# A recommendation tower's embedding lookup and dot interaction: twelve tables found by matmuls, 66 gathers, one PSUM ring of three banks

**Trace summary.** One profiled execution on the slowest core, in us unless ns is written; L12 is line 12 of the kernel. 1 busy time (PEld: TensorE's weight loads), 2 busy tenths in 40 slices (PEclk: granted clock), 3 DMA queues, 4 the chain that ended last, 5 costly groups with the idle time before them and its releaser, 6 DMA issues.

```text
span 169.6 us, 3361 instructions
## 1 busy us (share of the span) xinstructions
PE 104.7 (62%) x1500; PEld 85.1 (50%) x1500; DVE 56.5 (33%) x68; ACT 61.8 (36%) x90; POOL 76.3 (45%) x81
## 2 busy tenths in 40 slices
PE   6899999964210110000265968981966965797685
PEld 5677777752110000000244856981864955596583
DVE  5599999992000000000001296940031002200310
ACT  3299998680000000000020273504237512763132
POOL 4777787777777777774053057772000000000000
PEclk9999999996555555555555599998799999999999
DMA  3997655349732121211001001221000000000000
GB/s 103 239 241 176 164 163 166 107 117 282 216 90 50 46 62 46 54 54 46 0 15 50 0 15 46 56 58 33 4 4 0 0 4 4 0 4 4 4 4 0
DMA packets 5196, 11.57 MB, mean 68 GB/s; under 512 B 1841, under 2 KB 2353, under 8 KB 5181
## 3 DMA queue, kind: packets, MB, share of 16 engines
q1 hardware_dynamic: 2812, 6.49, 13.8%
q0 software_dynamic: 2368, 4.85, 11.5%
HBM read 11.34 MB, written 0.00 MB: 67 GB/s over the span
## 4 chain that ended last, share of the span: by engine, by line
PE 52%; issue 32%; ACT 9%; another core or an unknown queue 3%; DVE 2%; POOL 0%; DVEq 0%; POOLq 0%
PE turn_ps L384 16%; PE gram_ps L414 11%; PE chain L446 7%; PE gram_ps L384 5%; ACT rowsT L590 4%; PE turn_ps L397 3%; PE turn_ps L355 3%; PE ids_ps L349 2%; PE chain L462 2%; DVE gram L523 2%; ACT high L545 1%; PE chain L345 1%; ACT h2T L612 1%; ACT pairs L599 1%
## 5 line engine op out<-in xcount | busy, mean ns | idle before, releaser
L323 POOL DMA_INDIRECT rows<-tbl,ids_sb x74 | 75.5, 1020 | 40.5 <-issue 21.3
L414 PE MATMUL gram_ps<-rowsT 128*27 128x27 f32 x1024 | 20.1, 201 | 48.7 <-issue 47.0
L414 PEld LDWEIGHTS gram_ps<-rowsT 128*27 128x27 f32 x1024 | 15.4, 111 | 53.9 <-issue 51.9
L590 ACT COPY rowsT<-turn_ps 128x512 f32<-128x512 f32 (+2 forms) x18 | 19.1, 1086 | 54.8 <-PE turn_ps L397 54.8
L503 DVE TENSOR_TENSOR marks<-ids_ps,row_no 125x1024 fp32r<-125x1024 f32 (+1 forms) x34 | 35.3, 1088 | 6.1 <-PE ids_ps L349 6.1
L523 DVE STREAM_TRANSPOSE gram<-gram_ps 128x864 f32<-128x864 f32 x4 | 4.3, 1082 | 89.8 <-PE gram_ps L414 89.8
L384 PE MATMUL turn_ps<-marks,high 125*128 125x384 f32 (+2 forms) x64 | 25.6, 405 | 2.9 <-ACT rowsT L590 1.6
L384 PE MATMUL turn_ps<-marks,low 125*128 125x384 f32 (+2 forms) x64 | 24.0, 380 | 0.0
L446 PE MATMUL chain<-zT,w_sb 128*128 128x128 f32 (+1 forms) x96 | 13.6, 298 | 4.8 <-ACT h1T L606 4.1
L384 PEld LDWEIGHTS turn_ps<-marks,high 125*128 125x128 f32 x64 | 13.4, 209 | 6.2 <-issue 3.0
L446 PEld LDWEIGHTS chain<-zT,w_sb 128*128 128x128 f32 (+1 forms) x96 | 12.6, 208 | 5.3 <-ACT h1T L606 4.3
(11 more groups left out here) (38 smaller groups left out, 78.1 us busy)
## 6 DMA issues: line engine op xcount, KB each, us to landing
raw<-tbl SPq DMA_DIRECT2D x10, 448.0 KB
rows<-tbl,ids_sb POOLq DMA_INDIRECT x74
raw<-tbl SPq DMA_DIRECT2D x10, 52.0 KB
w_sb<-w SPq DMA_DIRECT2D x2, 256.0 KB
w_sb<-w SPq DMA_DIRECT2D x1, 512.0 KB
w_sb<-w SPq DMA_DIRECT2D x1, 222.0 KB
ids_sb<-ids SPq DMA_DIRECT2D x1, 37.0 KB, 1.9
zT<-denseT SPq DMA_DIRECT2D x1, 32.0 KB
```

Source lines behind the costliest of these rows:

```text
L323: nc.gpsimd.indirect_dma_start(out=rows[0:n, i % ROW_BUFS, s, :], out_offset=None, in_=tables[PLACES[s]], in_offset=bass.IndirectOffsetOnA ...
L414: last = nc.tensor.matmul(gram_ps[s * STRIP:s * STRIP + F, g, 0:F], places, places, start=True, stop=True)
L590: nc.scalar.copy(rowsT_f[:, group[0]:group[-1] + 1, b0:b0 + n], src.rearrange("p (f b) -> p f b", b=n)).then_inc(taken, 1)
```

**Timings so far.**

| what | value |
|---|---|
| time, median of 3 | 171.53 us |
| profiled execution, its own time | 171.36 us |
| span of its profile | 169.6 us |
| TensorE matmuls | 104.7 us busy, 62% |
| TensorE weight loads | 85.1 us, 50% |
| VectorE | 56.5 us, 33% |
| ScalarE | 61.8 us, 36% |
| GpSimd | 76.3 us, 45% |
| chain that ended last | PE 52%, issue 32%, ACT 9% |
| mean granted TensorE clock | 0.819 of full |

**Task.**

```python
e = jnp.stack([tbl_0[ids[:, 0]], tbl_1[ids[:, 1]],
...
               tbl_26[ids[:, 26]]], axis=1)                 # 512 x 27 x 128
dot_products = jnp.einsum('bnd,bmd->bnm', inputs, inputs)
r, c = np.tril_indices(num_feas, k=-1)
flat_interactions = dot_products[:, c, r]                   # 512 x 351
...
h = jnp.concatenate([z, dense_ctx], axis=1)                 # 512 x 367
h = jnp.maximum(h @ W_top1 + b_top1, 0.0)                   # 512 wide
h = jnp.maximum(h @ W_top2 + b_top2, 0.0)                   # 256 wide
y = h @ W_top3
```

**Change tried.** Twelve tables are found by matmuls, among them two of 1250 rows in ten chunks, and 66 rows-of-tiles are gathered. Each find is in two halves. ScalarE makes the last marks of every table, from a PSUM bank of its own. Finds, turns, pairs and all layers share a ring of three PSUM banks (five until the first gram, whose banks are then free). ScalarE's copies of turns write with the features innermost, at a pitch of 28 rather than 27. A gram is issued in one piece. The order of the steps is a written list. The picking of pairs is in three parts, two on VectorE. The first layer's weights are loaded between the tables, not behind them. The warming matmuls ahead of the first and last gram are gone; there are 8 and 6 at the start rather than 4 and 5.

```diff
-ROWS, ROWS_EACH = 1000, 8
-TP = ROWS // ROWS_EACH
+TP = 125
 TP_EVEN = TP // 16 * 16
 
 
-FOUND = [(1, 0), (2, 0), (8, 0), (12, 0), (15, 0), (17, 128), (18, 128), (22, 128), (23, 128), (25, 256)]
-JOBS = [(s0, B - s0) for _, s0 in FOUND]
+FOUND = [(1, 0, 8), (2, 0, 8), (8, 0, 8), (12, 0, 8), (15, 0, 8), (17, 0, 8),
+         (18, 128, 8), (22, 128, 8), (23, 128, 8), (25, 128, 8), (0, 128, 10), (3, 128, 10)]
+JOBS = [(s0, B - s0) for _, s0, _ in FOUND]
+CHUNKS = [c for _, _, c in FOUND]
+MOST = max(CHUNKS)
...
-HELPED = 4
-BY_ACT = [u for u in UNITS if u[0] < HELPED and u[2] == ROWS_EACH]
+UNITS = [(j, c, c + chunks(n)) for j, (_, n) in enumerate(JOBS) for c in range(0, CHUNKS[j], chunks(n))]
+
+
+def units_of(j):
+    return [u for u in UNITS if u[0] == j]
+
+
+
+HALF = [units_of(j)[(len(units_of(j)) + 1) // 2][1] for j in range(len(JOBS))]
+
+
+def chunks_in(j, h):
+    return (0, HALF[j]) if h == 0 else (HALF[j], CHUNKS[j])
+
+
+def units_in(j, h):
+    return [u for u in units_of(j) if (u[1] >= HALF[j]) == bool(h)]
+
+
+HELPED = 12
+BY_ACT = [u for u in UNITS if u[0] < HELPED and u[2] == CHUNKS[u[0]]]
...
+F_PITCH = -(-F // PER_BANK) * PER_BANK
 GROUPS = [[range(g, min(g + PER_BANK, ng)) for g in range(0, ng, PER_BANK)] for ng in N_GATHERED]
-TURN_BANKS = 2
+RING_BANKS = 3
...
-WARM_ROWS = 6
-WARM = 5
-WARM_FIRST = 4
-WARM_SECOND = 5
+MIDDLE = EARLY + (F - EARLY) // 2
+
+
+WARM_FIRST = 8
+WARM_SECOND = 6
+GRAM_PARTS = 1
+
+
+ORDER = """
+find 0 0, find 0 1, find 1 0, find 1 1, find 2 0, find 2 1, turn 0 0, find 3 0, find 3 1, turn 0 1
+find 4 0, find 4 1, find 5 0, turn 0 2, turn 0 3, turn 0 4, turn 0 5, find 5 1, find 6 0, find 6 1
+find 7 0, turn 1 0, turn 1 1, find 7 1, gram 0 0, turn 1 2, find 8 0, find 8 1, find 9 0, pairs 0 0
+find 9 1, find 10 0, turn 1 3, find 10 1, find 11 0, find 11 1, pairs 0 1, l1 0 0, turn 2 0, gram 1 0
+l1 0 1, l1 0 2, l1 0 3, turn 2 1, l2 0 0, turn 2 2, turn 2 3, l2 0 1, pairs 1 0, l3 0, pairs 1 1
+gram 2 0, l1 1 0, l1 1 1, l1 1 2, l1 1 3, l2 1 0, turn 3 0, pairs 2 0, l2 1 1, turn 3 1, pairs 2 1
+l3 1, turn 3 2, l1 2 0, turn 3 3, l1 2 1, l1 2 2, l1 2 3, gram 3 0, l2 2 0, l2 2 1, pairs 3 0, pairs 3 1
+l3 2, l1 3 0, l1 3 1, l1 3 2, l1 3 3, l2 3 0, l2 3 1, l3 3
...
+    words = [w.split() for w in ORDER.replace("\n", ",").split(",") if w.strip()]
+    return [(kind, *(int(n) for n in at)) for kind, *at in words]
...
+RING = [s for s in STEPS if s[0] != "gram" and s[:1] + s[2:] != ("find", 1)]
+
+MOVED = [s for s in STEPS if s[0] == "turn" or s[0] == "find" and s[2] == 1]
 TURNS = [s for s in STEPS if s[0] == "turn"]
...
+def ring_at(step):
+    e = RING.index(step[:2] + (0,) if step[0] == "find" else step)
+    return e % (RING_BANKS + 2 if e < FIRST_RING else RING_BANKS)
...
-        rowsT = sb("rowsT", [P, B * F])
-        rowsT_f = rowsT[:, :].rearrange("p (b f) -> p f b", f=F)
-
-        raw = sb("raw", [TP, RAW_BUFS, ROWS_EACH * D])
-        high = sb("high", [TP, SPLIT_BUFS, ROWS_EACH * D], F32R)
-        low = sb("low", [TP, SPLIT_BUFS, ROWS_EACH * D], F32R)
+        rowsT = sb("rowsT", [P, B, F_PITCH])
+        rowsT_f = rowsT[:, :, :].rearrange("p b f -> p f b")
...
-        turn_ps = pb("turn_ps", [P, TURN_BANKS, BANK])
+        ring = pb("ring", [P, RING_BANKS, BANK])
         ids_ps = pb("ids_ps", [P, 2, BANK])
+        ids_too = pb("ids_too", [P, BANK])
         gram_ps = pb("gram_ps", [P, STRIP, STRIP])
 
-
-        chain = pb("chain", [P, 2, BANK])
...
+                    sp.wait_ge(low_ready, 2 * (k - RAW_BUFS + 1))
+                whole = tables[f].rearrange("(p r) d -> p (r d)", r=c)
+                if k == 0:
+                    for h in range(2):
+                        d0, d1 = (x * D for x in chunks_in(k, h))
+                        for p0, p1 in ((0, TP_EVEN), (TP_EVEN, TP)):
+                            sp.dma_start(raw[p0:p1, k, d0:d1], whole[p0:p1, d0:d1]).then_inc(first_half_in[h], 16)
+                else:
+                    for p0, p1 in ((0, TP_EVEN), (TP_EVEN, TP)):
+                        sp.dma_start(raw[p0:p1, k % RAW_BUFS, 0:c * D],
+                                     whole[p0:p1, :]).then_inc(raw_in[k % RAW_BUFS], 16)
                 if k == 1:
                     sp.dma_start(small_sb[:, :], small).then_inc(small_in, 16)
-            sp.dma_start(zT[DENSE_AT:DENSE_AT + DENSE, BLOCKS - 1, :], denseT).then_inc(dense_in, 16)
-            for c in range(BLOCKS):
-                sp.dma_start(w1_sb[0:K_IN[c], c, :], w1[c * P:c * P + K_IN[c], :]).then_inc(w1_in, 16)
-            sp.dma_start(w2_sb[:, :, :], w2.rearrange("(m p) n -> p m n", p=P)).then_inc(w2_in, 16)
+                if k == 4:
+                    sp.dma_start(zT[DENSE_AT:DENSE_AT + DENSE, BLOCKS - 1, :], denseT).then_inc(dense_in, 16)
+                if 4 <= k < 4 + BLOCKS:
+                    c = k - 4
+                    whole_16 = K_IN[c] // 16 * 16
+                    for p0, p1 in ((0, whole_16), (whole_16, K_IN[c])):
+                        if p1 > p0:
+                            sp.dma_start(w1_sb[p0:p1, c, :], w1[c * P + p0:c * P + p1, :]).then_inc(w1_in, 16)
+                if k == 4 + BLOCKS:
+                    sp.dma_start(w2_sb[:, :, :], w2.rearrange("(m p) n -> p m n", p=P)).then_inc(w2_in, 16)
...
-                e = RING.index(step)
-                banks = TURN_BANKS + 2 if e < FIRST_RING else TURN_BANKS
-                if e >= banks:
-                    pe.wait_ge(taken, e - banks + 1)
+                at = RING.index(step)
+                held = [s for s in RING[:at] if ring_at(s) == ring_at(step)]
+                if held:
+                    kind, i, *part = held[-1]
+                    if kind == "pairs":
+                        pe.wait_ge(z_ready, 2 * i + part[0] + 1)
+                    elif kind == "l1":
+                        pe.wait_ge(h1_ready, M1 * i + part[0] + 1)
+                    elif kind == "l2":
+                        pe.wait_ge(h2_ready, M2 * i + part[0] + 1)
+                    elif kind == "l3":
+                        pe.wait_ge(y_ready, i + 1)
+                    else:
+                        pe.wait_ge(taken, MOVED.index(("find", i, 1) if kind == "find" else held[-1]) + 1)
                 return ring_bank(step)
...
+            def spread_ids_too(j):
+                b0, n = JOBS[j]
+                if j >= 1:
+                    pe.wait_ge(away_ready, j)
+                nc.tensor.matmul(ids_too[:, 0:n], pick[:, j, :], fids_r[:, b0:b0 + n],
+                                 start=True, stop=True).then_inc(spread_too, 1)
...
+                    half = step[2]
+                    bank = use_ring(step) if half == 0 else ring_bank(step)
+                    pe.wait_ge(low_ready, 2 * i + half + 1)
+                    for unit in units_in(i, half):
                         _, c0, c1 = unit
-                        if c1 == ROWS_EACH and i + 2 < len(JOBS):
+                        if c1 == CHUNKS[i] and i + 2 < len(JOBS):
                             spread_ids(i + 2)
+                        if i + 1 < HELPED and (c0 == 0 if i else c1 == CHUNKS[i]):
+                            spread_ids_too(i + 1)
...
-                    half = step[2]
-                    if half == 0:
-
-                        pe.wait_ge(taken, in_ring)
+                    part = step[2]
+                    if part == 0:
+
+                        pe.wait_ge(taken, LAST_OF[i] + 1)
                         if i >= 1:
 
-                            pe.wait_ge(regrouped, i)
-                    for g in range(half * STRIP // 2, (half + 1) * STRIP // 2):
+                            pe.wait_ge(regrouped, 2 * i)
+                    for g in range(part * STRIP // GRAM_PARTS, (part + 1) * STRIP // GRAM_PARTS):
                         for s in range(n // STRIP):
-                            at = (b0 + s * STRIP + g) * F
-                            places = rowsT[:, at:at + F]
+                            places = rowsT[:, b0 + s * STRIP + g, 0:F]
                             last = nc.tensor.matmul(gram_ps[s * STRIP:s * STRIP + F, g, 0:F], places, places,
                                                     start=True, stop=True)
...
                 elif kind == "pairs":
                     n = TILES[i][1]
+                    bank = use_ring(step)
                     if step[2] == 0:
                         pe.wait_ge(early_ready, i + 1)
-                        if i >= 1:
-
-                            pe.wait_ge(y_ready, i)
                     else:
+                        pe.wait_ge(middle_ready, i + 1)
                         pe.wait_ge(late_ready, i + 1)
...
+                    bank = use_ring(step)
+                    for c in range(BLOCKS):
+                        if m == 0 and c < 2:
+                            pe.wait_ge(z_ready, 2 * i + c + 1)
+                        last = nc.tensor.matmul(bank[:, 0:n],
+                                                w1_sb[0:K_IN[c], c, m * P:(m + 1) * P],
```

(136 more changed lines are left out.)

129 lines of the change are left out of this document (65 added, 64 removed).

**Effect.** Change in run time: -11.1%.

The changed kernel takes 153.33 us (median of 10 runs, 151.56 to 154.87), the kernel before 172.63 us beside it. The ratio is 0.889, with a 95% interval of 0.8831 to 0.8949: 11% faster, some 19 us, where about 6 were forecast. Some executions of either kernel are over 1.5% slower than its fastest; the ratios with an interval leave those out.

What follows compares the result with a forecast made beforehand. TensorE was taken to bound the kernel, as much by missing instructions as by work. The terms 2.5 - 9.8 + 8.2 + 1 - 5 - 5 + 2 summed to -6 us, giving 165 us, range 130 to 173.

Steps and rivals of the forecast that it cites:

- The first gram crawls because the gathers' traffic holds back the supply of instructions: First gram: TensorE, busy 1.19 and 0.82 of 10 us, lacks instructions, held back by gathers' traffic; expected again.
- A crawl stays in the first gram, and its end hangs on the stream of gathers: First gram: 59 gathers run without a wait, against 57, so the crawl ends 2.5 us later.
- Work ahead of the crawl's end is free: three finds leave the tail, two ten-chunk tables and a wider one come in, together -0.6 us: Tail: three finds leave, -9.8 us; two ten-chunk tables enter, +8.2; a table found for 384 columns adds about 1.
- The tail loses most of the 5.78 us for which ScalarE's part of the chain hung on an unseen queue, -5: Tail: most of the 5.78 us in which the chain hung on an unseen queue while gathers ran goes, -5 us.
- Small waits between turns and copies, about -5 us, a guess: Tail: three banks, and layers spread between turns and copies, remove about 5 us of small waits.
- Marks for twelve tables on ScalarE give back 2 us: ScalarE: marks for twelve tables may return 2 us.
- Slower through a gram that crawls whole: First gram: whole, it crawls, layers queue, tile 3's gathers slow the finds: 178 us; chance of slower 0.12.

**Why the prediction was right on the crawl and wrong on the size.**

The main cause of the measured 19 us is that in the changed kernel less work meets GpSimd's gathers. While they run, other engines stand idle for "issue" or "remote", waiting for nothing that the trace shows: with the gathers held back, the first gram took 2.88 us; with them beside it, 37, most of it at one pass in some 2 us (the crawl). The change has 66 gathers instead of 74, of which only 7 instead of 17 are left behind the first crawl. Putting eight needless gathers back into the first stream alone made the kernel 165.4 us (from 153.3), eight behind all others 160.0 us. With the first gram in halves again, so that resumed gathers meet its second half, it took 160.2 us. These effects overlap with each other and with the price of the two new tables, and are not to be added up.

Point by point:

- *The first gram crawls because the gathers' traffic holds back the supply of instructions.* That the gathers cause it is right, as the 2.88 us show. That instructions are what is late is not shown, and what the trace has of their transfers speaks against it: the queue whose packets go with TensorE's work moved nothing between 55 and 90 us, yet 148 passes of the gram ran in one go from 88.24 to 90.00 us.
- *A crawl stays in the first gram, and its end hangs on the stream of gathers.* Right, with some luck in the size. It ended at 88.24 us, not 84.35: 3.9 us later, for 2.5 forecast. The stream itself ended 6.3 us later (84.97 for 78.67), as GpSimd also stood still for 2.90 us, and the crawl then ended 3.3 us behind it, not 5.7. With eight gathers more the gram ended 11.4 us later, though there it was ScalarE that stood still, for 18.7 and 16.3 us, and the gram began only at 88.23 us; with eight fewer in the first stream it ended 11.0 us earlier.
- *Work ahead of the crawl's end is free: three finds leave the tail, two ten-chunk tables and a wider one come in, together -0.6 us.* Right that it is free: moving two of the finds behind the gram cost 5 to 7 us. Behind the crawl, find matmuls are busy for 14.6 + 2.2 = 16.8 us before and 14.1 after, 2.6 less for 0.6 forecast, but some 1.8 of that are the clock: the first find behind the crawl ran its first 12 matmuls in 4.14 us at half clock, a later one in 2.36.
- *The tail loses most of the 5.78 us for which ScalarE's part of the chain hung on an unseen queue, -5.* Right in kind: the chain of waits has no such step in the tail any more; one of 4.37 us now stands at 45 us, ahead of the crawl's end.
- *Small waits between turns and copies, about -5 us, a guess.* This is the step that failed. It priced gathers in the first crawl alone and put all other idle time down to PSUM banks and copies. The copies are worth some 1.5 us, not clear of the noise (155.2 us with them undone). What the term left out was larger: the second half of the gram, crawling in the kernel before from 87 to 92 us, costs 7.0 us when it is put back into the changed kernel; and ten gathers fewer behind the crawl, where eight needless ones cost 5 to 6 us. Both were in the trace of before: passes in sixes with 0.4 us of "issue" between them, beside gathers that had resumed at 86.28 us. In all, TensorE's time without a matmul behind the first crawl fell from 9.5 + 12.7 = 22.2 to 1.0 + 8.1 = 9.0 us, 13 us where 10 were forecast, and its busy time there by 9.6 us, of which the forecast had only the finds: turns 3.4 us (38 transposes instead of 52, as fewer gathers are left), finds 2.6, what is left of the first gram and the others 2.3, the warming matmuls 1.4. A part of these is TensorE's clock, which the forecast had at nothing: in the kernel before it was granted 0.50 of full speed until some 13 us after the crawl's end, and in the changed kernel until some 3 us after it; no run takes this apart from the rest. Less the 3.9 us of the later crawl, that is the 18.9 us of the spans.
- *Marks for twelve tables on ScalarE give back 2 us.* Not seen as such: ScalarE has 8 us more work, all of it ahead of the crawl's end, where it is free; behind it, it is busy for 29.3 us instead of 32.6.
- *Slower through a gram that crawls whole.* The opposite: it got its last 226 passes in 2.85 us in one go, since the turn that frees the next gathers stood behind it; with that turn between its halves again, the kernel took 160.2 us.

That the order alone did it was also tried on the kernel before: the whole gram and three finds ahead gave 165.6 us, under half of the gain, since its 17 gathers behind the crawl then ran in one stream and the second gram crawled beside them for 11 us. The number of gathers had to fall as well, or they had to lie where they stopped no engine.

**What to carry to other kernels.**

When an engine's row says "issue" or "remote" while nothing else is busy but a stream of indirect DMAs, count each gather as a cost of its own, whether or not anything waits for it (here 1.4 us each for eight in the first stream, some 0.7 each for eight behind all others). Look first whether the idle engine waits for another that stands still. Fill the time ahead of the stream's end with work that is ready, put what sets the next gathers free behind a dense run of small instructions and not into it, and look for the same gaps once more after the first stream. A move that clears one such spot can open the next, so price all later gathers too: here moving two turns behind the gram gained 11 us at the crawl and under 5 at the end.

**What the runs showed of the hardware.**

Gathers, one each 1.25 us and at 52 GB/s in all, with the DMA engines a fifth busy, brought TensorE down to a pass in 2 to 3 us. The gaps mostly stand on a grid of 0.70 us (1.20, 1.90, 2.60 us of "issue" between passes of 0.2). It isn't only dense small matmuls: with the gathers held back and run later, ScalarE stood still for 16.0 us and VectorE for 9.0 us, for "remote", and with eight gathers more ScalarE did for 18.7 and 16.3 us. GpSimd itself waited 2.90 us so in the changed kernel. TensorE's granted clock in the changed kernel falls to 0.50, the lower of its two levels, at some 57 us, 3 us into the crawl, stays there for the rest of it, and is 0.54 on the mean of the 226 passes that end it.

That instructions come late is read from "issue" and from the fact that several engines are hit; it was not shown, nor what holds the engines. In the changed kernel's page the queues marked "instruction" moved:

```profile
q8 instruction: 12, 0.20, 0.5%
q14 instruction: 3, 0.02, 0.1%
```

No packet of queue 8 falls between 55 and 90 us. The crawl does not end with the landing of one, then: by 90.00 us 148 of the last 226 passes had run. The same holds for the kernel before, where none falls between 48 and 89 us and the crawl ends at 84.35.

The Trainium skill says in "Runtime: NRT & Kernel Launch", section "Instruction fetch mechanics", that each engine's instructions stream in by its own DMA queue in blocks of 16 KiB, or 256 instructions, and that this is mostly hidden. The size agrees with the packets of queue 8, 0.20 MB in 12. That it is hidden doesn't hold here: even where no gather runs, the second, third and fourth gram of the changed kernel each have a gap of 0.8 to 2.0 us for "issue". A packet of queue 8 starts within 109 to 110, 121 to 122 and 135 to 136 us, and the gaps end at 112.10, 123.60 and 137.85 us, each 2 to 3 us after that start:

```profile
112.10 1.01 PE L460 MATMUL gram_ps<-rowsT 128*27 128x27 f32 x98 [1.99 <-issue]
123.60 0.38 PE L460 MATMUL gram_ps<-rowsT 128*27 128x27 f32 x26 [2.02 <-issue]
137.85 1.17 PE L460 MATMUL gram_ps<-rowsT 128*27 128x27 f32 x117 [0.80 <-issue]
```

So these short gaps go with a packet, which is also why queue 8 is taken for TensorE's here, and the long crawl beside the gathers doesn't.
